# Attention with two heads at a time on TensorE, two banks for the transposes and one for the products

### Which function is being tuned?

```python
def attn(Q, K, V, mask, Wq, Wk, Wv, Wo, bo):        # 32 x 256 x 512
    q, k, v = Q @ Wq.T, K @ Wk.T, V @ Wv.T           # 16 heads of 32
    q, k = apply_rope(q), apply_rope(k)
    scores = einsum('bnhd,bmhd->bhnm', q, k) / sqrt(32)
    scores = where(mask and causal, scores, -inf)
    out = einsum('bhnm,bmhd->bnhd', softmax(scores), v)
    return out.reshape(b, s, d) @ Wo.T + bo

def ffn(x, wg, wu, wd):                              # hidden 1536, weights / 127
    return (silu(x @ wg.T) * (x @ wu.T)) @ wd.T

x = x + tanh(g_xattn) * attn(layernorm(x), ctx, ctx, mask, ...)
x = x + tanh(g_ffn) * ffn(layernorm(x), ...)
```

### Which lines change?

TensorE's body goes through the slots in pairs: two scores, two transposes, both halves of a projection, and at the end of every second pair the products of a group. The scores are taken one slot further ahead. Transposed probabilities alternate between two banks, and the products have one bank in place of two. ScalarE copies the inverses ahead of the transposed probabilities, VectorE copies its share of the latter one slot later and does the last rotary products of q together in slot 5, GpSimd normalises both halves of x first, and the split of the first batch's context is moved to the start.

```diff
--- before.py
+++ after.py
@@ -134,8 +134,8 @@
 
         proj_ps = [pb(f"proj_ps{n}") for n in range(3)]
         score_ps = [pb(f"score_ps{n}") for n in range(2)]
-        probt_ps = pb("probt_ps")
-        out_ps = [pb(f"out_ps{n}") for n in range(2)]
+        probt_ps = [pb(f"probt_ps{n}") for n in range(2)]
+        out_ps = pb("out_ps")
 
         consts_loaded = sem("consts_loaded")
         weight_loaded = [sem(f"w{n}_loaded") for n in weights]
@@ -362,20 +362,22 @@
                                             ALU.subtract).then_inc(out_split, 1)
 
             def body(b):
+                for t in range(TT):
+                    normalise(b + 2, t)
                 rope("k", b + 1, 0)
-                normalise(b + 2, 0)
                 rope("k", b + 1, 1)
-                normalise(b + 2, 1)
                 split_out(b + -1, 2)
                 rope("q", b + 1, 0)
                 split_out(b + -1, 3)
                 rope("q", b + 1, 1)
                 residual(b + -1)
-                split_ctx(b + 2)
+                if not (b + 2).is_first:
+                    split_ctx(b + 2)
                 split_out(b, 0)
                 inverse_std(b + 3)
                 split_out(b, 1)
 
+            split_ctx(Batch(0))
             inverse_std(Batch(0))
             body(Batch(-2))
             body(Batch(-1))
@@ -417,7 +419,7 @@
 
                 act.wait_ge(pv_done, b.count(HG, h // HG - 1))
                 act.wait_ge(prob_transposed, b.count(H, h + 1))
-                nc.scalar.activation(probt[:, h % 8, :], probt_ps[:, 0:3 * P], ACT.Copy).then_inc(probt_copied_act, 1)
+                nc.scalar.activation(probt[:, h % 8, :], probt_ps[h % 2][:, 0:3 * P], ACT.Copy).then_inc(probt_copied_act, 1)
 
             def round_x(b, u):
                 if b.exists:
@@ -440,7 +442,7 @@
 
                 act.wait_ge(out_scaled, b.count(KT, g))
                 act.wait_ge(pv_done, b.count(HG, g + 1))
-                nc.scalar.activation(rcp_across[:, :], out_ps[g % 2][:, S:2 * S], ACT.Copy).then_inc(rcp_copied, 1)
+                nc.scalar.activation(rcp_across[:, :], out_ps[:, S:2 * S], ACT.Copy).then_inc(rcp_copied, 1)
 
             def round_out(b, g):
                 if not b.exists:
@@ -455,9 +457,9 @@
 
             def body(b):
                 for s in range(H):
-                    copy_probt(*b.head(s - 2))
                     if s % HG == 0:
                         copy_rcp(*b.group(s // HG - 2))
+                    copy_probt(*b.head(s - 2))
                     exponentials(b, s)
                     if s in (6, 8):
                         copy_v(b + 1, (s - 6) // 2)
@@ -568,7 +570,7 @@
 
                 dve.wait_ge(pv_done, b.count(HG, h // HG - 1))
                 dve.wait_ge(prob_transposed, b.count(H, h + 1))
-                nc.vector.tensor_copy(probt[:, h % 8, :], probt_ps[:, 0:3 * P]).then_inc(probt_copied_dve, 1)
+                nc.vector.tensor_copy(probt[:, h % 8, :], probt_ps[h % 2][:, 0:3 * P]).then_inc(probt_copied_dve, 1)
 
             def invert_sums(b, g):
                 if not b.exists:
@@ -592,7 +594,7 @@
 
                 dve.wait_ge(out_split, b.count(KT, g - 1))
                 dve.wait_ge(rcp_copied, b.count(HG, g + 1))
-                nc.vector.tensor_tensor(out_sb[:, g % 2, :], out_ps[g % 2][:, 0:S], rcp_across[:, :],
+                nc.vector.tensor_tensor(out_sb[:, g % 2, :], out_ps[:, 0:S], rcp_across[:, :],
                                         ALU.mult).then_inc(out_scaled, 1)
 
             def add_residual(b, t):
@@ -606,7 +608,7 @@
             def body(b):
                 for s in range(H):
                     mask_scores(b, s)
-                    copy_probt(*b.head(s - 2))
+                    copy_probt(*b.head(s - 3))
                     if s % HG == 0:
                         scale_out(*b.group(s // HG - 2))
                     if s % HG == 1:
@@ -620,15 +622,14 @@
                     if s == 3:
                         rope_cos("q", b + 1, 0)
                         rope_sine("q", b + 1, 0)
-                    if s == 4:
+                    if s == 5:
                         rope_cos("q", b + 1, 1)
-                    if s == 5:
                         rope_sine("q", b + 1, 1)
                     if s == 7:
                         padding(b + 1)
                     if s in (7, 9):
                         split_x(b + 2, (s - 7) // 2)
-                    if s == 8:
+                    if s == 8 and not (b + 2).is_first:
                         round_ctx(b + 2)
                     if s == 11:
                         build_mask(b + 1)
@@ -644,6 +645,7 @@
 
             dve.wait_ge(consts_loaded, 16 * CONSTS)
             first = Batch(0)
+            round_ctx(first)
             for t in range(TT):
                 statistics(first, t)
             variance(first)
@@ -751,14 +753,14 @@
                 if not b.exists:
                     return
 
-                last_b, last_h = b.head(h - 1)
+                last_b, last_h = b.head(h - 2)
                 if dve_copies(last_h):
                     pe.wait_ge(probt_copied_dve, copied_by_dve(last_b, last_h))
                 else:
                     pe.wait_ge(probt_copied_act, copied_by_act(last_b, last_h))
                 pe.wait_ge(exp_done, b.count(H, h + 1))
                 for k in range(3):
-                    last = nc.tensor.transpose(probt_ps[:, k * P:(k + 1) * P], prob[:, h % 4, k * P:(k + 1) * P], identity[:, :])
+                    last = nc.tensor.transpose(probt_ps[h % 2][:, k * P:(k + 1) * P], prob[:, h % 4, k * P:(k + 1) * P], identity[:, :])
                 last.then_inc(prob_transposed, 1)
 
             def products(b, g):
@@ -769,10 +771,10 @@
                 if g == 0:
                     pe.wait_ge(v_copied, b.count(TT, TT))
 
-                pe.wait_ge(out_scaled, b.count(KT, g - 1))
+                pe.wait_ge(out_scaled, b.count(KT, g))
                 pe.wait_ge(probt_copied_dve, copied_by_dve(b, HG * g))
                 pe.wait_ge(probt_copied_act, copied_by_act(b, HG * g + HG - 1))
-                bank = out_ps[g % 2]
+                bank = out_ps
                 for t, (queries, lo) in enumerate(((slice(0, S), 0), (slice(P, S), S))):
                     for q in range(HG):
                         h = HG * g + q
@@ -784,21 +786,24 @@
                 last.then_inc(pv_done, 1)
 
             def body(b):
-                for s in range(H):
-                    score(*b.head(s + 1))
-                    transpose_probs(*b.head(s - 2))
-                    if s % HG == HG - 1:
-                        products(*b.group(s // HG - 1))
+                for s in range(0, H, 2):
+                    for h in (s + 2, s + 3):
+                        score(*b.head(h))
+                    for h in (s - 2, s - 1):
+                        transpose_probs(*b.head(h))
                     if s in (6, 8):
                         transpose_x(b + 2, (s - 6) // 2)
-                    if s < 4:
-                        project_across("q", b + 1, s // 2, s % 2)
-                    elif s < 8:
-                        project_along("v", b + 1, s // 2 - 2, s % 2)
-                    elif s < 12:
-                        project_along("o", b + -1, s // 2 - 4, s % 2)
-                    else:
-                        project_across("k", b + 2, s // 2 - 6, s % 2)
+                    for half in range(2):
+                        if s < 4:
+                            project_across("q", b + 1, s // 2, half)
+                        elif s < 8:
+                            project_along("v", b + 1, s // 2 - 2, half)
+                        elif s < 12:
+                            project_along("o", b + -1, s // 2 - 4, half)
+                        else:
+                            project_across("k", b + 2, s // 2 - 6, half)
+                    if s % HG == 2:
+                        products(*b.group(s // HG - 1))
 
             pe.wait_ge(consts_loaded, 16 * CONSTS)
             body(Batch(-2))
```

### What does the profiler show before the change?

How to read it: one execution, slowest core, us unless ns; L and a number is a source line. 1 busy time by engine, 2 the same in 40 slices (tenths; PEclk the granted TensorE clock), 3 DMA queues, 4 the chain that set the end, 5 groups by cost and what they waited for, 6 DMA issues and landing times. The chain is left out here.

```text
span 2507.3 us, 51160 instructions
## 1 busy us (share of the span) xinstructions
PE 2369.6 (95%) x17786; PEld 2108.6 (84%) x17786; DVE 1487.5 (59%) x4769; ACT 1141.5 (46%) x3691; POOL 860.1 (34%) x838
## 2 busy tenths in 40 slices
PE   4899999999999999999986899999999999999999
PEld 3788778788887888878875899999999999999998
DVE  3666666666676676666655555555555555555554
ACT  1566565666666566666664422222222222222222
POOL 5667475766757567576630000000000000000000
PEclk9999999999999999999997999999999999999999
DMA  5776767667676676766663200000000000000010
GB/s 148 134 145 134 137 129 137 126 141 146 134 150 123 138 142 134 145 133 139 129 98 133 69 35 26 26 35 35 35 24 28 34 35 35 18 35 35 35 35 18
DMA packets 97410, 223.51 MB, mean 89 GB/s; under 512 B 16512, under 2 KB 21120, under 8 KB 96640
## 3 DMA queue, kind: packets, MB, share of 16 engines
q1 hardware_dynamic: 97152, 220.20, 40.9%
HBM read 85.92 MB, written 33.55 MB: 48 GB/s over the span
## 5 line engine op out<-in xcount | busy, mean ns | idle before, releaser
L405 ACT ACTIVATE prob<-prob,neg_max 128x128 f32<-128x128 f32 (+1 forms) x1024 | 456.0, 449 | 178.9 <-DVE neg_max L560 177.3
L1136 PE MATMUL gu_ps<-ffn_xt_hi,ffn_hi 128*128 128x256 f32 x3072 | 500.3, 285 | 8.1 <-issue 4.8
L952 ACT ACTIVATE th<-gu_ps 128x256 f32<-128x256 f32 x384 | 147.6, 384 | 765.9 <-PE gu_ps L1136 765.9
L1136 PE MATMUL gu_ps<-ffn_xt_lo,ffn_hi 128*128 128x256 f32 x3072 | 493.1, 283 | 0.0
L1136 PEld LDWEIGHTS gu_ps<-ffn_xt_hi,ffn_hi 128*128 128x128 f32 x3072 | 444.4, 191 | 38.9 <-issue 9.1
L1046 DVE SCALAR_TENSOR_TENSOR silu<-th,gu_ps 128x256 f32<-128x256 f32 x384 | 161.8, 421 | 492.7 <-ACT th L952 492.7
L1136 PEld LDWEIGHTS gu_ps<-ffn_xt_lo,ffn_hi 128*128 128x128 f32 x3072 | 423.8, 191 | 0.0
L932 POOL TENSOR_TENSOR ffn_rstd<-ffn_var_eps,ffn_minus_half 128x2 f32<-128x2 f32 x32 | 22.6, 707 | 1094.0 <-DVE ffn_var_eps L1028 1094.0
L420 ACT ACTIVATE probt<-probt_ps 128x384 f32<-128x384 f32 x384 | 188.5, 491 | 295.1 <-PE probt_ps L761 291.9
L560 DVE CUSTOM_DVE_ANT_0 prob<-score_ps,mask_sb 128x128 f32<-128x128 f32 (+1 forms) x1024 | 319.5, 349 | 0.0
L1148 PE MATMUL down_ps<-ffn_hi,hid_lo 128*128 128x512 f32 x768 | 304.7, 397 | 0.0
(11 more groups left out here) (103 smaller groups left out, 5206.3 us busy)
## 6 DMA issues: line engine op xcount, KB each, us to landing
k_stack<-kt_hi SPq DMA_DIRECT2D x256, 128.0 KB, 4.7
q_stack<-qt_hi SPq DMA_DIRECT2D x256, 128.0 KB, 4.6
ctx_raw<-in_ctx_t SPq DMA_DIRECT2D x32, 512.0 KB, 5.3
x_raw<-in_x SPq DMA_DIRECT2D x32, 512.0 KB, 3.5
k_stack<-kt_lo SPq DMA_DIRECT2D x128, 128.0 KB, 4.6
q_stack<-qt_lo SPq DMA_DIRECT2D x128, 128.0 KB, 5.2
x_res<-in_x SPq DMA_DIRECT2D x32, 512.0 KB, 6.2
x_scratch<-x_res SPq DMA_DIRECT2D x32, 512.0 KB, 2.9
```

Source lines behind the costliest of these rows:

```text
L405: last = nc.scalar.activation(prob[:, h % 4, lo:hi], prob[:, h % 4, lo:hi], ACT.Exp, bias=neg_max[:, h % 4, t:t + 1], scale=-1.0, accum_ou ...
L952: nc.scalar.activation(th[:, k % 2, :], gu_ps[k % 3][:, 0:S], ACT.Tanh, scale=0.5 * DEQ).then_inc(tanh_done, 1)
L1136: last = nc.tensor.matmul(gu_ps[k % 3][:, w * S:(w + 1) * S], weights[:, k, w, i * P:(i + 1) * P], xt[:, b.c, i, :], start=(n == 0), stop= ...
```

### What were the times without the change?

| | |
|---|---|
| median of 3 runs | 2519.66 us (2506.51 to 2520.95) |
| the profiled execution's time, its span | 2509.12 us, 2507.3 us |
| mean granted TensorE clock | 0.985 of full speed |
| busy share: TensorE, its weight loads, VectorE, ScalarE, GpSimd | 95%, 84%, 59%, 46%, 34% |
| TensorE busy from 300 to 1200 us (attention) | 859.5 of 900 us, clock 0.99 to 1.00 |
| copies of the inverses in these 900 us, one for each group of four heads | 91, so a batch every 39.6 us |
| TensorE busy from 1450 to 2500 us (FFN) | 1049.6 of 1050 us |

### What happened to the run time?

Run time went up by 13.8%.

The changed kernel takes 2858.9 us (median of 4 runs, 2855.96 to 2859.95) against 2513.09 us for the kernel before in the same runs: a ratio of 1.1376, 95% interval 1.1326 to 1.1426, some 346 us slower. The forecast was 2755 us, 2640 to 2860 us, slower with a chance of 0.90: the direction came true and the time lies at the very top of the range.

What follows compares the result with a forecast made beforehand. TensorE was taken to bound attention, at about 39.5 us a batch. 7.0 + 2.4 + 1.5 - 2.9 - 0.7 = +7.3 us a batch, times 32 batches about +235 us, FFN unchanged: 2755 us, range 2640 to 2860 us.

Steps and rivals of the forecast that it cites:

- The chain: Attention, four times a batch: TensorE stands while ScalarE copies, VectorE scales and masks, with handovers; about 1.75 us each, 7 us a batch.
- VectorE's other work inside it: Attention, between scaling and mask: context rounding, a rotary product, a residual sum with statistics, once each; together some 2.4 us a batch.
- A further 1.5 us behind the split of x: Attention: the split of x on VectorE delays the masks behind it; 1.5 us a batch allowed.
- The old waits that go: Attention: TensorE's waits for masked scores (48.8 us) and spread inverses (16.5 us) in 900 us can go; 2.9 us a batch.
- The 0.7 us: Attention: heads in pairs save TensorE perhaps 0.7 us a batch, from eight fewer changes between kinds of matmul.
- The rivals: Follow-up runs' rivals, attention: one bank holds the products up, or pairs make masks late by VectorE's load; no chance given.

### Why was the prediction right in direction and short in size?

The main cause of the 346 us is a chain of dependences that TensorE meets after every group of four heads. It ends the products last in a pair of slots and next wants the score of an odd head, whose bank is free once the head two before is masked. VectorE masks that head only after it has scaled the same products, which waits for ScalarE's copy. Putting only the scaling behind that mask, with TensorE's order, pairs and banks as in the change, brought the kernel from 2858.9 to 2593.95 us, 265 us of the 346.

The forecast named this chain, its direction and its place. Its sum was 7.3 us a batch, 235 us in all; the trace has 11.6 us a batch. The range held, but by 1.1 us (2858.9 of at most 2860 us), and that is luck: the sum lacked a term of over 4 us.

- **The chain, forecast at 7.0 us a batch, and VectorE's other work inside it, forecast at 2.4 us: nearly right.** In the fifth of a batch's 16 slots, where nothing else stands in it, TensorE waited 1.44 us, where 1.75 was forecast: four times 1.44 are 5.8 us. With a cosine product, the rounding of the context, and a residual with statistics in it, the waits were 2.03, 2.17 and 2.69 us, together 2.6 us more than three times 1.44.
- **A further 1.5 us behind the split of x: too high as the kernel ran.** TensorE waited 0.32 us there, and its weight loads had waited 0.38 us there in the kernel before, so little of this was new. It was 1.43 and 0.31 us in a run in which useless matmuls in TensorE's waits kept the clock up.
- **The old waits that go, 2.9 us a batch: too high.** That figure adds up waits of weight loads, which partly pass while matmuls run; TensorE itself stood only 1.8 us a batch before (40.5 of 900 us), so no more could go. The old causes did go: the wait for the spread inverses, and VectorE's wait for GpSimd ahead of a cosine product (63.5 us in the 900 before, none after).
- **Where the sum fell short: it has no term for TensorE's clock.** The forecast took every matmul at the rate of before. The granted clock in attention went from 0.99 to 0.90, and TensorE's work in a batch from 37.8 to 42.4 us. In a run whose only difference was 32 useless matmuls a batch in TensorE's waits the clock was 0.99, the work without them 38.4 us, and the kernel 81 us faster (2777.8 us); so about 4.0 of these 4.6 us are the clock. The clock is 0.50 from 818 to 820 us, after TensorE stood from 814 to 816 us. The Trainium skill says in "Advanced Engine Details and Errata", section Clock Domains, that the array's clock is gated to 1.2 GHz when idle; the trace agrees in the level, but here the low clock comes after the stand, when TensorE is at work again, and behind the waits of 1.44 us it did not come at all.
- **The account closes.** TensorE's standing went from 1.8 to 8.8 us a batch, 7.0 us more where the forecast's terms make 8.0; its work rose by 4.6 us where 0.7 us less was forecast, from fewer changes between kinds of matmul. Together 11.6 us, and a batch went from 39.6 to 51.2 us. The 0.7 us can't be resolved in this.
- **The rivals.** One bank for the products is not what holds TensorE up in the trace: no wait for that bank is among its waits. No run gave the second bank back. With the products placed ahead of the projection 167 us came back (2691.41 us), but then VectorE waited for projections that now end with the pair (0.5, 1.7 and 1.6 us a batch) ahead of the same odd masks. Moving three further instructions of VectorE behind those masks without the scaling changed nothing (2854.45 us). Moving them with the scaling was worse than the scaling alone (2644.14 against 2593.95 us), because one of them came to stand behind the split of x, and a copy of VectorE that took 2.17 us beside GpSimd fell into the same slot. With the split and the building of the mask moved too, the kernel came to 2553.31 us, still 1.5% above the one before. So the larger part of the loss is the order on VectorE against TensorE's new order. Whether pairs and whole halves would pay with no late mask stays open: the last of these kernels still waited 3.5 us a batch, most of it one wait of 2.89 us behind two instructions that build the next batch's mask, which took 3.72 us beside GpSimd in place of 0.61.

### What carries over to other kernels?

When an engine is made to finish a result at the end of a block and begin the next with a wait on another engine, follow that other engine's program in order: every instruction that stands there ahead of the awaited one and needs the block's last result becomes a wait of the first engine. Then look in the trace at the clock behind these waits. Here it fell to 1.2 GHz behind the three longer ones of a batch and cost some 4 us beside 7 us more standing, while behind those of 1.44 us it did not fall. Before an instruction of VectorE is moved into a slot that looks free, look at what GpSimd does in that slot: three kinds of instruction took four to seven times as long beside it.

### What did the runs show of the hardware that was not expected?

Three of VectorE's instructions from SBUF to SBUF stretch when GpSimd is at work: the rounding of the context took 2.88 us in place of 0.69 (started 0.02 us after a GpSimd addition of 2.36 us), the copy of the spread inverses 2.17 us in place of 0.29 (GpSimd subtraction of 2.35 us), the two that build the mask 3.72 us together in place of 0.61. Each ended 0.15 to 0.54 us after GpSimd's did. Not all do: the reciprocal of the row sums, also from SBUF to SBUF, kept its 0.19 us beside GpSimd, and the masks and scalings, which read PSUM, kept their 0.28 and 0.42 us. The Trainium skill's "SBUF — State Buffer", section "SBUF: two separate sides", calls the port pair that the two engines share an exclusive lock, held for a whole instruction while the other blocks; the trace agrees for these three, with the numbers above.
